# Key copies ahead of the first maxima, maxima transfers ahead of bulk loads, second query sums on GpSimd

### What does this kernel compute?

```python
xn = layernorm(x)                                 # x: 8 x 512 x 256
out = x + attention(xn) + mixture_of_depths(xn)   # the second term: 256 of 512 tokens through an FFN

def attention(x):                                 # H=16 heads, KV=4 key heads, HD=64
    q = (x @ Wq).reshape(b, l, H, HD).transpose(0, 2, 1, 3)
    k = (x @ Wk).reshape(b, l, KV, HD).transpose(0, 2, 1, 3)
    v = (x @ Wv).reshape(b, l, KV, HD).transpose(0, 2, 1, 3)
    k = jnp.repeat(k, GROUPS, axis=1)
    v = jnp.repeat(v, GROUPS, axis=1)
    q = q * cos + _rotate_half(q) * sin
    k = k * cos + _rotate_half(k) * sin
    attn = jnp.einsum('bhqd,bhkd->bhqk', q, k) / math.sqrt(HD)
    attn = attn + slopes[None, :, None, None] * rel[None, None, :, :]
    attn = jax.nn.softmax(attn, axis=-1)
    out = jnp.einsum('bhqk,bhkd->bhqd', attn, v)
    return out.transpose(0, 2, 1, 3).reshape(b, l, H * HD) @ Wo
```

### What does the change do?

Five things are changed.

- In every step, the second half of the query sums (n = 1) goes from DVE to POOL, and so does the second half of the key sums, once per batch item. POOL gets both between its row-sum additions.
- On DVE the multiplications of the keys (`turn_keys`) go behind the maxima of units 0 and 1 of group 2; the first query sum and the multiplications of the queries are placed up to two units later, and the first key sum goes from unit 3 to unit 4.
- On the SP queue the small transfers of the maxima and the swaps of the queries are issued ahead of the loads of `xT` and of the position bias.
- At the start of phase two DVE copies the high parts of the first keys and queries, which DMAs brought before; the small row copies that DVE made go to ACT.
- At the start, PE's first query projection and value projection are interleaved with the first maxima.

```diff
--- before.py
+++ after.py
@@ -750,7 +750,7 @@
 
     w_hi, w_lo = sem("w_hi"), sem("w_lo")
     rows_set, late_rows, mem_set = sem("rows_set"), sem("late_rows"), sem("mem_set")
-    alibi_in, hi_in, lo_in = [sem("alibi_in0"), sem("alibi_in1")], [sem("k_hi_in"), sem("q_hi_in")], [sem("k_lo_in"), sem("q_lo_in")]
+    alibi_in, hi_set, lo_in = [sem("alibi_in0"), sem("alibi_in1")], sem("hi_set"), [sem("k_lo_in"), sem("q_lo_in")]
     slopes, keyrows = kept.slopes, kept.swapped[:, 0]
 
     def slope_rows(j, g):
@@ -872,20 +872,18 @@
                          dram["alibi"][g:g + 1].to_broadcast([P, G * L])).then_inc(alibi_in[g % 2], 16)
 
         load_alibi(0)
-        for n, done in enumerate((hi_in, lo_in)):
-            at = slice(2 * n, 2 * n + 2)
-            sp.dma_start(k[:, at].bitcast(F32), kept.ks[:, at].bitcast(F32)).then_inc(done[0], 16)
-            sp.dma_start(q[:, 0, at].bitcast(F32), kept.qs[:, 0, at].bitcast(F32)).then_inc(done[1], 16)
+        sp.dma_start(k[:, 1:4].bitcast(F32), kept.ks[:, 1:4].bitcast(F32)).then_inc(lo_in[0], 16)
+        sp.dma_start(q[:, 0, 2:4].bitcast(F32), kept.qs[:, 0, 2:4].bitcast(F32)).then_inc(lo_in[1], 16)
         load_alibi(1)
         sp.wait_ge(rows_set, 4)
         swap_queries(1)
         for g in range(2):
             place_v(0, g)
         place_max(0, 0)
-        load_alibi(2)
         swap_queries(2)
         for g in (2, 3):
             place_v(0, g)
+        load_alibi(2)
         sp.wait_ge(kept.rs_out, 16 * B)
         load_acc(0)
 
@@ -902,15 +900,15 @@
                     load_acc(b)
                 if g == 1 and past(b, 1):
                     store_out(b - 1)
+                if not (is_last(b) and g == KV - 1):
+                    place_max(s + 1, (g + 1) % KV)
+                if projects(b, g):
+                    swap_queries(s + 3)
                 if g == 0 and not is_last(b):
                     sp.wait_ge(q_mm, 2 * (s + 4))
                     load_xt(sp, dram, kept, b + 1)
                 if s + 3 < STEPS:
                     load_alibi(s + 3)
-                if not (is_last(b) and g == KV - 1):
-                    place_max(s + 1, (g + 1) % KV)
-                if projects(b, g):
-                    swap_queries(s + 3)
                 if g == KV - 1 and not is_last(b):
                     for kv in range(2):
                         place_v(b + 1, kv)
@@ -924,11 +922,11 @@
 
     @block.gpsimd
     def _(pool):
+        pool.memset(mx[:], 0.0).then_inc(mem_set, 1)
         pool.memset(krow[:].bitcast(F32), 0.0).then_inc(mem_set, 1)
         for g in range(KV):
             pool.memset(qrow[:, g].bitcast(F32), 0.0).then_inc(mem_set, 1)
             if g == 0:
-                pool.memset(mx[:], 0.0).then_inc(mem_set, 1)
                 pool.memset(ones[:], 1.0).then_inc(mem_set, 1)
 
         def lo_queries(f, g, n):
@@ -940,6 +938,17 @@
             pool.wait_ge(k_hi, 2 * b + n + 1)
             pool.tensor_tensor(k[:, 2 + n], kcos[:, n], k[:, n].bitcast(F32),
                                ALU.subtract).then_inc(k_lo, 1)
+
+        def sum_queries(f, n):
+            pool.wait_ge(swap_in, SWAP_IN * (f + 1))
+            pool.wait_ge(q_mul, 4 * (f + 1))
+            pool.wait_ge(q_sum, 2 * f + n)
+            pool.tensor_tensor(straight[:, n], straight[:, n], swapped[:, n], ALU.subtract).then_inc(q_sum, 1)
+
+        def sum_keys(b, n):
+            pool.wait_ge(kswap_in, SWAP_IN * (b + 1))
+            pool.wait_ge(k_sum, 2 * b + n)
+            pool.tensor_tensor(kcos[:, n], kcos[:, n], kswapped[:, n], ALU.subtract).then_inc(k_sum, 1)
 
         def output_lo(r, half, slot):
             pool.wait_ge(oh_done, r + 1)
@@ -969,7 +978,11 @@
             for g in range(KV):
                 s = 4 * b + g
                 for u in range(UNITS):
-                    if u == (3 if g == 2 else 2) and rotates(b, g):
+                    if u == (3 if g >= 2 else 2) and rotates(b, g):
+                        sum_queries(s + 2, 1)
+                    if u == 2 and g == 3 and not is_last(b):
+                        sum_keys(b + 1, 1)
+                    if u == (3 if g >= 2 else 2) and rotates(b, g):
                         lo_queries(s + 2, (g + 2) % KV, 0)
                     if u == 4 and rotates(b, g):
                         lo_queries(s + 2, (g + 2) % KV, 1)
@@ -1039,9 +1052,10 @@
 
         act.wait_ge(kept.keyrows_in, 2 * 16)
         act.wait_ge(kept.slopes_in, 2 * 16)
-        act.wait_ge(mem_set, 2)
-        act.activation(*key_rows_of(1), ACT.Copy).then_inc(rows_set, 1)
-        act.activation(*slope_rows(1, 0), ACT.Copy).then_inc(rows_set, 1)
+        act.wait_ge(mem_set, 3)
+        for j in range(2):
+            act.activation(*key_rows_of(j), ACT.Copy).then_inc(rows_set, 1)
+            act.activation(*slope_rows(j, 0), ACT.Copy).then_inc(rows_set, 1)
         for half in range(2):
             values(0, half, (bank_o, bank_d)[half])
         for n in range(2):
@@ -1070,7 +1084,7 @@
                         keys_hi(b + 1, 0)
                     if u == 0 and g == 0 and past(b, 1):
                         keys_hi(b, 1)
-                    if u == (2 if g == 2 else 1) and rotates(b, g):
+                    if u == (2 if g >= 2 else 1) and rotates(b, g):
                         queries_hi(s + 2, (g + 2) % KV, 0)
                     if u == 2 and (past(b, 1) or g > 0):
                         invert(2 * s - 1)
@@ -1095,11 +1109,9 @@
 
     @block.vector
     def _(dve):
-        dve.wait_ge(kept.slopes_in, 2 * 16)
-        dve.wait_ge(kept.keyrows_in, 2 * 16)
-        dve.wait_ge(mem_set, 2)
-        dve.tensor_copy(*key_rows_of(0)).then_inc(rows_set, 1)
-        dve.tensor_copy(*slope_rows(0, 0)).then_inc(rows_set, 1)
+        dve.tensor_copy(k[:, 0], kept.ks[:, 0].bitcast(F32)).then_inc(hi_set, 1)
+        for m in range(2):
+            dve.tensor_copy(q[:, 0, m], kept.qs[:, 0, m].bitcast(F32)).then_inc(hi_set, 1)
 
         def turn_queries(f, n):
 
@@ -1121,7 +1133,7 @@
             if past(b, 2):
                 dve.wait_ge(k_lo, 2 * b - 1 + n)
             else:
-                dve.wait_ge(hi_in[0], 16)
+                dve.wait_ge(hi_set, 3)
                 dve.wait_ge(lo_in[0], 16)
             dve.tensor_tensor(kcos[:, n], bank_f[n][:], cos[:], ALU.mult).then_inc(k_mul, 1)
             dve.tensor_tensor(ksin[:, n], bank_f[n][:], sin[:], ALU.mult).then_inc(k_mul, 1)
@@ -1181,11 +1193,12 @@
                 dve.wait_ge(acc_done, n - TT + 1)
             dve.tensor_tensor(acc[:, t], bank[:, 0:D], acc[:, t], ALU.add).then_inc(acc_done, 1)
 
-        for n in range(2):
-            turn_queries(1, n)
-        dve.wait_ge(mem_set, 4)
+        dve.wait_ge(mem_set, 1)
         for i in range(UNITS):
-            if i == TT:
+            if i == 2:
+                for n in range(2):
+                    turn_queries(1, n)
+            if i == UNITS - 1:
                 for n in range(2):
                     sum_queries(1, n)
             maxima(0, 0, i, FIRST[i % 2])
@@ -1211,23 +1224,22 @@
                         negate(s + 1)
                     if u == 0 and g % 2 == 1:
                         add_part(g, 1)
-                    if u == 0 and g == 2 and not is_last(b):
-                        for n in range(2):
-                            turn_keys(b + 1, n)
                     if (m := max_unit(b, g, u)):
                         maxima(*m)
+                    if u in (0, 1) and g == 2 and not is_last(b):
+                        turn_keys(b + 1, u)
                     if u in (0, 1) and g % 2 == 1:
                         add_part(g, u + 2)
                     if u == 6 and g % 2 == 0:
                         add_part(g, 0)
-                    n = u - (1 if g == 2 else 0)
-                    if n in (0, 1) and rotates(b, g):
-                        sum_queries(s + 2, n)
+                    n = u - (0, 0, 2, 1)[g]
+                    if n == 0 and rotates(b, g):
+                        sum_queries(s + 2, 0)
                     if u == 3 and (past(b, 1) or g > 0):
                         normalize(2 * s - 1, 1)
-                    if (g, u) in ((2, 3), (3, 2)) and not is_last(b):
-                        sum_keys(b + 1, g - 2)
-                    n = u - (3 if g % 2 == 1 else 4)
+                    if u == 4 and g == 2 and not is_last(b):
+                        sum_keys(b + 1, 0)
+                    n = u - (5 if g == 2 else 4)
                     if n in (0, 1) and projects(b, g):
                         turn_queries(s + 3, n)
                     if u == 7:
@@ -1314,12 +1326,15 @@
             f, n, m, t = 4 * b + g, g // 2, i // TT, i % TT
             if i == 0:
                 if isinstance(b, int) and b == 0:
-                    pe.wait_ge(hi_in[0], 16)
+                    if n == 0:
+                        pe.wait_ge(hi_set, 1)
+                    else:
+                        pe.wait_ge(lo_in[0], 16)
                 else:
```

(9 more changed lines are left out.)

### Where does the old version spend its time?

The page is one execution under the profiler, slowest core; times in us unless marked ns, Lnnn a source line. Parts: engine busy times, 40 slices in busy tenths (PEclk is TensorE's granted clock), DMA queues, the critical chain, the costliest instruction groups (busy, mean ns, idle before and its releaser), DMA issues.

```text
span 1140.1 us, 21210 instructions
## 1 busy us (share of the span) xinstructions
PE 1055.6 (93%) x6960; PEld 664.6 (58%) x6960; DVE 879.4 (77%) x2018; ACT 556.4 (49%) x819; POOL 754.0 (66%) x408
## 2 busy tenths in 40 slices
PE   3889996799999999999999999999999999999997
PEld 3889995445555555655465546555555555555454
DVE  7999987778776877787778777877777777868633
ACT  4645543545454545444444444455444544445544
POOL 3456635577765676767676767766777676768764
PEclk9989999799999999999999999999999999999999
DMA  5543236232134212421242123312422141212100
GB/s 197 184 149 103 102 97 209 80 100 67 26 93 95 75 39 56 130 74 37 56 129 74 38 56 111 88 42 56 111 72 59 47 121 58 72 38 57 38 2 19
DMA packets 62119, 92.85 MB, mean 81 GB/s; under 512 B 23266, under 2 KB 41060, under 8 KB 61548
## 3 DMA queue, kind: packets, MB, share of 16 engines
q1 hardware_dynamic: 62060, 92.16, 28.5%
HBM read 47.57 MB, written 16.78 MB: 56 GB/s over the span
## 4 chain that ended last, share of the span: by engine, by line
PE 46%; DVE 13%; issue 13%; POOL 7%; DMA 2%; ACT 2%; SPq 1%; POOLq 0%; DVEq 0%; ACTq 0%
PE a_bank_s L1360 12%; PE a_bank_o L1383 10%; PE a_bank_f L1286 6%; DVE a_scanned L1146 6%; PE a_bank_d L1396 4%; PE a_bank_m L1329 3%; PE a_bank_s L1370 3%; PE a_bank_f L110 3%; POOL a_psum L961 3%; DVE kept_work L1116 2%; PE a_bank_f L1274 2%; POOL a_q L936 2%; ACT kept_qs L1066 2%; POOL a_ol L946 2%; DVE a_bank_d L1165 1%
## 5 line engine op out<-in xcount | busy, mean ns | idle before, releaser
L1146 DVE CUSTOM_DVE_ANT_0 a_scanned<-a_bank_m,a_alibi 128x512 bf16<-128x512 f32 x502 | 325.7, 686 | 184.4 <-PE a_bank_m L1329 181.0
L1066 ACT ACTIVATE kept_qs<-a_bank_s 128x1024 f32<-128x1024 f32 x256 | 262.2, 1024 | 360.2 <-PE a_bank_s L1370 360.1
L957 POOL TENSOR_TENSOR a_psum<-kept_qs 128x1024 f32<-128x1024 f32 x64 | 153.1, 2392 | 254.0 <-PE a_bank_d L1396 136.6
L961 POOL TENSOR_TENSOR a_psum<-a_psum,kept_qs 128x1024 f32<-128x1024 f32 x126 | 303.6, 2410 | 15.4 <-ACT kept_qs L1066 7.9
L1383 PE MATMUL a_bank_o<-kept_qs,a_v 128*64 128x512 f32 x1024 | 251.4, 606 | 0.1
L1360 PE MATMUL a_bank_s<-a_q,a_k 64*128 64x512 f32 x1536 | 241.2, 418 | 2.0 <-ACT kept_qs L1066 0.9
L1360 PEld LDWEIGHTS a_bank_s<-a_q,a_k 64*128 64x128 f32 x1536 | 128.5, 185 | 123.2 <-issue 71.6
L1383 PEld LDWEIGHTS a_bank_o<-kept_qs,a_v 128*64 128x64 f32 x1024 | 62.7, 136 | 117.0 <-issue 108.2
L1329 PE MATMUL a_bank_m<-a_k,a_q 64*128 64x512 f32 x502 | 106.1, 417 | 19.7 <-DVE a_mx L1146 16.8
L1116 DVE TENSOR_TENSOR kept_work<-kept_work 128x512 f32<-128x512 f32 x62 | 103.8, 1675 | 3.5 <-DMA kept_work<-a_qsin 3.5
L1370 PE MATMUL a_bank_s<-a_qrow,a_krow 64*128 64x512 f32 x512 | 101.7, 392 | 2.0 <-DMA a_qrow<-a_nml 2.0
(11 more groups left out here) (199 smaller groups left out, 1723.5 us busy)
## 6 DMA issues: line engine op xcount, KB each, us to landing
a_alibi<-in_alibi SPq DMA_DIRECT2D x32, 512.0 KB, 3.7
kept_work<-a_qsin SPq DMA_DIRECT2D x124, 128.0 KB, 2.3
kept_xT<-scratch_xt SPq DMA_DIRECT2D x16, 512.0 KB, 5.4
kept_xT<-scratch_xt SPq DMA_DIRECT2D x32, 256.0 KB, 6.2
kept_qs<-in_x SPq DMA_DIRECT2D x8, 512.0 KB, 4.1
scratch_xt<-kept_outs SPq DMA_DIRECT2D x8, 512.0 KB, 4.6
scratch_xt<-xTl SPq DMA_DIRECT2D x8, 512.0 KB, 5.3
scratch_res<-kept_acc SPq DMA_DIRECT2D x8, 512.0 KB, 3.1
```

Of the source, the lines that this page charges most:

```text
L957: pool.tensor_tensor(psum[:], p[:, 0], p[:, 1], ALU.add).then_inc(psum_done, 1)
L961: pool.tensor_tensor(psum[:], psum[:], p[:, kt], ALU.add).then_inc(psum_done, 1)
L1066: act.activation(p[:, kt], bank_s[:], ACT.Exp).then_inc(exp_done, 1)
L1146: dve.tensor_tensor_reduce(out=scanned[:, j], in0=bank[:, j], in1=alibi[:, g % 2, i // TT, j], scale=1.0, scalar=LOWEST, op0=ALU.add, op1= ...
```

### How fast was the old version?

| | before |
|---|---|
| time, median of 3 runs | 1139.36 us (1138.7 to 1141.05) |
| profiled execution: its own time | 1141.94 us |
| profiled execution: span of the trace | 1140.1 us |
| PE busy | 1055.6 us, 93% |
| DVE busy | 879.4 us, 77% |
| ACT busy | 556.4 us, 49% |
| POOL busy | 754.0 us, 66% |
| phase two begins | about 184 us |

### What was predicted before the run?

PE was taken to set the pace in phase two's steady part, its visible idle time nearly all spent on DVE. 24 - 3 + 3 = 24 us, of which 22 counted, gave 1117 us, between 1106 and 1133 us.

### Did it help?

| | before | after |
|---|---|---|
| time, median of 8 runs each, side by side | 1140.26 us (1138.7 to 1144.58) | 1145.78 us (1142.72 to 1147.88) |
| profiled execution: its own time, and the span | 1141.94 us, 1140.1 us | 1142.72 us, 1140.9 us |
| mean granted clock of PE in it, share of full speed | 0.986 | 0.979 |
| DVE busy | 879.4 us, 77% | 814.3 us, 71% |
| POOL busy | 754.0 us, 66% | 786.1 us, 69% |

The account below looks back on a forecast made before the run.

Parts of the forecast that it names:

- PE's idle time for DVE's maxima: In phase two's steady part PE waits 32.6 us on DVE around the maxima; about three quarters, 24 us, should go.
- New waits give back 3 us: Later multiplications holding back PE's projections, and POOL's added operations holding up ACT's rounding of queries, cost 3 us.
- The strongest way to the other side: POOL's late sums make ACT stand before exponentials; PE waits 1.5 us 31 times; 1166 us; slower by over 0.2%: 0.08.
- POOL gets 38 operations: POOL takes 38 operations of about 1.5 us, 57 us, which can hold up ACT's rounding; at 66% busy it has room.
- A query sum costs 1.675 us on DVE: Average query sum between DVE's reductions takes 1.675 us; 31 of them, 52 us, leave DVE.
- The start gains 3 us: At phase two's start, with copies on DVE, the first maxima begin some 3 us earlier, then bounded by the position-bias load.

### Why was the prediction wrong?

The prediction was 1117 us; measured were 1145.78 us, 0.43% slower than before.

**The main cause.** In group 2 the change moved DVE's first query sum from unit 1 to unit 2 and left ACT's rounding of its result where it was, ahead of the exponential of unit 3. ACT works in order, so once per batch item it stood for 3.15 us before the rounding, and PE stood 2.97 us for the exponential (21.5 us in all, counting one old wait of 0.9 us). With that one sum put back in unit 1 the kernel took 1123.91 us, 1.7% faster than before; with ACT's rounding moved behind the exponential instead, 1126.3 us. In the kernel before, with nothing given to POOL, moving both sums of group 2 one unit later made the same wait (21.6 us) and cost 2.0%.

**Point by point.**

- PE's idle time for DVE's maxima is 32.6 us, and three quarters of it will go. The size was right: those waits fell to 9.1 us, by 23.5 us, against 24 us forecast. Which of the moves did it was not tried alone. It was not the seven second sums of group 2: with them given back to DVE the waits stayed at 9.1 us.
- New waits give back 3 us. This is the step that failed. Together they gave back 23.5 us, 20.6 us of it the wait for ACT's exponential. Even with the first sum put back in unit 1 PE's other waits were 8.5 us longer than before, and not 3 us: PE then also waited for ACT's rounding of the keys (3.8 us) and for its copies of the outputs (3.1 us). The prediction looked for new waits in two places: multiplications made later, which cost 2.6 us at the output projections, and POOL's 38 more operations. With POOL's second sum of group 2 given back to DVE the kernel got no faster (1151.02 us), so that one isn't the cause; what the other sums on POOL cost or bring was not tried alone. The sum that stayed on DVE and only changed its unit was not checked against its reader on ACT. The trace of before had what was needed: a sum of 2.81 us in group 2, which ended 0.04 us before the rounding that reads it began.
- The strongest way to the other side was that ACT stands before an exponential. The victim was right and the culprit wrong. It was priced as POOL being late in 31 steps; it was DVE being late in seven. POOL's sums did hold ACT up for 1.5 us in group 3, once in each of seven batch items, and PE had no wait for ACT there.
- POOL gets 38 operations, 31 of them query sums, 57 us. It got 37 (30 and 7), of about 1.29 and 1.75 us, and was busy for 32 us more. With the same 37 operations on POOL and DVE's first sum of group 2 put back, the kernel took 1123.91 us, so they didn't decide the outcome.
- A query sum costs 1.675 us on DVE. The mean hid the spread. A sum takes 0.68 us alone and up to 2.84 us beside a POOL addition. With the colliding addition held back on POOL, the sum took 0.69 us, the wait fell from 2.97 to 0.85 us, and the kernel took 1129.77 us. About 2.1 us of each wait is thus this collision.
- Nothing was set down for the clock. After four of the seven waits it fell to half, and the batch items with a fall (the first apart) took 0.9 to 2.9 us longer than the two without. In batch items without a fall the kernels before and after are nearly equal (115.9 and 115.8 us). So the waits traded even, 38.6 us for 38.6 us, and the kernel after, 2.5 us ahead at the second batch item, was 1.5 us behind at the seventh; three of the falls lie between. The profiled execution was the fastest of the eight. The mean granted clock was 0.973 to 0.980 in all eight runs of the changed kernel. In the 33 runs of the kernel before that were taken beside the experiments it was 0.981 to 0.989, but for two at 0.978 and 0.980. How many falls an unprofiled run had is not recorded.
- The start gains 3 us. It gained 2.0 us at the first transpose.

**The sizes together.** Between the kernel with the sum put back and the changed one the profiled spans differ by 21.5 us. PE's idle time makes 15.0 us of it (38.6 less 23.6 us). The rest, 6.5 us, was not measured separately. The falls of the clock can hold it: between 240 and 1120 us the changed kernel lost 10.2 us of clock (one minus the granted clock, times the stretch) and the kernel with the sum put back 1.9 us, all of it at the end. That difference of 8.3 us is a bound on their price.

### What carries over to other kernels?

When an instruction moves in one engine's program, find its reader in the other engine's program and what stands behind that reader: an engine that works in order passes a late input on to everything after it, whether they need it or not. Check the price at the new place too, since the same DVE sum cost 0.7 or 2.8 us depending on what POOL did beside it. And compare the granted clock before a trade of waits is called even: here the same sum of idle time, with pieces of 3 us in it, came with more falls of the clock.

### What did the runs show of the hardware?

- A DVE subtraction with both inputs in SBUF (128x512, f32) that began 0.11 us after a POOL addition of 2.40 us took 2.84 us and ended 0.55 us after it; with the addition held back it took 0.69 us. So it got next to nothing done while POOL ran, and the profile counts all of it as busy; the busy share of DVE overstates its work. The Trainium skill, "SBUF — State Buffer", section "SBUF: two separate sides", says that the port pair which the two share is an exclusive lock held for a whole instruction; the traces here agree.
- The granted clock of PE fell to 0.50 after four of the seven waits of 2.74 to 2.97 us in one execution, and after all seven new waits in another (the kernel with the POOL sum given back). In the kernel before it fell once between 240 and 1120 us, at a DMA wait of 2.00 us, and after none of its seven waits of 1.57 and 1.58 us; with its two sums of group 2 moved one unit later it fell after six of seven such waits. The length of the wait alone thus doesn't settle it, and what does was not found out. The Trainium skill, "TensorE: Matmul & The Clock Gate", section "Part 1: The HAM clock gate (the "warmup" mystery)", says that "the default state is throttled, and activity releases the throttle", with which falls behind waits of 1.6 to 3 us agree.
